# Ten resident tables split in two for float32r look-ups, and the slots of all samples in one array that the products read with a stride

## The chip, the cores and the metric

One core of one Trainium2 chip. The metric is the device time of one execution in microseconds (us), the median of the runs shown; less is better. Engines: PE is TensorE (PEld its weight loads), DVE is VectorE, ACT is ScalarE, POOL is GpSimd, SP is SyncE, which here only issues transfers.

## The reference

A recommendation model's tower for 512 samples. Each sample has 128 dense features and one row of 128 numbers from each of 26 tables, picked by an id. Eight tables have 1000 rows, nine have 1250, eight have 12500 and one has 125000. The 27 vectors of a sample give 351 products of pairs, and these with the dense features (twice) go through three layers:

```python
e = jnp.stack([tbl_0[ids[:, 0]], ..., tbl_25[ids[:, 25]]], axis=1)
combined = jnp.concatenate((dense[:, None, :], e), axis=1)
interactions = jnp.einsum('bfd,bgd->bfg', combined, combined)
z = jnp.concatenate((dense, interactions[:, iu, ju]), axis=1)
h = jnp.concatenate([z, dense], axis=1)
h = jnp.maximum(h @ W_top1 + b_top1, 0.0)
h = jnp.maximum(h @ W_top2 + b_top2, 0.0)
y = h @ W_top3
```

## The kernel before, in words

The work has two parts: the tables, and four tiles of 128 samples (`TILES`).

**Resident tables.** The eight tables of 1000 rows are loaded whole (`table`, eight rows on each of 128 partitions, 512 KB each) by SP, each behind its ids, broadcast to all partitions (`ids_i`, 256 KB). Their rows are found by matmul. ACT casts the ids to float16 (`ids_h`, L537). For each of eight rows k, DVE makes a bf16 `mask`, 1 where a sample's id is that partition's row k (`make_mask`, L430 to L434). The float32 table is taken as three bf16 parts: its upper half-words read in place, and those of `rest` (L449), and `low` (L454), the two subtractions of DVE. `look_up` on PE (L267 to L287) adds 3 x 8 matmuls, a part's row k by mask k, into a PSUM bank; ACT copies that into `known` (`keep`, L523). The order is a table by hand:

```python
LOOKUPS = [(0, 0, 4, 0), (1, 0, 4, 1), (2, 0, 4, 0), (3, 0, 4, 1), (4, 0, 3, 0), (5, 0, 3, 1), (6, 0, 2, 0),
           (7, 0, 2, 1),
           (6, 2, 3, 2), (7, 2, 3, 1), (4, 3, 4, 2), (5, 3, 4, 1), (6, 3, 4, 2), (7, 3, 4, 1)]
```

Each entry is table, first tile, end tile, bank. The first eight come ahead of the tiles and cover all samples for tables 0 to 3, three tiles for 4 and 5, two for 6 and 7. The other six, one tile each, lie between the tiles' work (`AFTER_PRODUCTS`, `AT_END`, `STRAIGHT`).

**Gathered tables.** The other 18 tables' rows come by indirect DMA on POOL (L260), 128 rows of one table per instruction, 72 in all, in five groups per tile, into `emb`, which holds two tiles; from tile 2 on a group waits until PE has turned that group two tiles back (`s_tr`, L258). PE transposes each to features by samples (`turn`, L289), and ACT or DVE copies the group into `xT` (`pack`).

**A tile.** `xT` holds, for a sample, its 27 slots side by side in a pitch of 32 (5 zero). ACT packs the known slots there too (`pack_known`, L513). `interact` (L324) runs 128 products in 32 rounds of four, one per 32-column strip of the array, each a float32 matmul (two instructions) of a sample's block by itself into `prod`. Half way the next tile's group 0 and half of the dense part (`dense_part`) are put between. Then `mlp` (L348): DVE transposes `prod` into `inter_s` in two instructions (L470), copies a wrap-around (L474) and picks; ACT picks the others (L560); three PE transposes (L361) and three copies give `pairs`. Layer 1 (L308), layer 2 (L385), layer 3 (L393) follow, with relus on ACT and DVE. The next tile's groups are turned in fixed gaps (`FILL`, L301). `keep_busy` (L313) is dummy matmuls, at the start and in the last tile.

PE, DVE and ACT each run one list in order; all waits are on semaphores. So an instruction that waits holds all that is behind it on its engine.

## Time and profile before

| | us |
|---|---|
| median of 3 runs | 114.78 |
| lowest, highest | 113.65, 116.64 |
| the profiled execution, whole | 115.18 |
| its span, first to last instruction | 113.4 |

The profile is one execution. Its times count from the span's start; the 1.78 us by which the whole is longer lie around the span. Busy shares are over the span. A chain of work is followed back from the last instruction; "issue" there is time in which the engine waited for nothing that the profile shows. Ends of matmuls are modelled, so their spacing tells more than their length.

### The profile page before, as it was taken

How to read it: one execution, taken by the hardware profiler on the slowest of the kernel's cores; microseconds unless marked ns; L12 is line 12 of the kernel's file. 1: busy time of each engine (PE TensorE's matmuls, PEld its weight loads, DVE VectorE, ACT ScalarE, POOL GpSimd, SP SyncE). 2: the span in 40 equal slices, each digit the busy share in tenths (PEclk: the TensorE clock that was granted, in tenths of full speed). 3: DMA queues.
4: the chain of work that ended last, by engine and by line, in shares of the span. 5: the costliest groups of instructions: out<-in, count | busy, mean ns of one | idle time of the engine just before them, and what ended most of it. 6: DMA issues, size and time to landing. Idle time of an engine off the chain costs nothing.

```text
span 113.4 us, 3801 instructions
## 1 busy us (share of the span) xinstructions
PE 101.3 (89%) x1680; PEld 78.1 (69%) x1680; DVE 58.3 (51%) x144; ACT 35.3 (31%) x73; POOL 71.2 (63%) x80
## 2 busy tenths in 40 slices
PE   4959999999999999989999979999599939929993
PEld 4923444444565997868988878988498829819990
DVE  0079999999999999927150251420053500105121
ACT  5032031220302757203682015940025172102031
POOL 7777776777777777777677777767776770000000
PEclk9999999999999999999999999999999985996799
DMA  2999999999922111121112111112221121000000
GB/s 47 208 390 394 387 379 379 379 360 238 262 80 59 49 46 52 52 68 54 46 51 71 52 52 55 61 54 54 64 56 48 46 68 30 0 6 6 0 0 1
DMA packets 6222, 13.33 MB, mean 118 GB/s; under 512 B 1758, under 2 KB 2270, under 8 KB 6206
## 3 DMA queue, kind: packets, MB, share of 16 engines
q1 hardware_dynamic: 3758, 8.36, 22.5%
q0 software_dynamic: 2304, 4.72, 14.0%
q8 instruction: 13, 0.21, 0.8%
q10 hardware_dynamic: 144, 0.01, 0.1%
q14 instruction: 3, 0.02, 0.1%
HBM read 13.08 MB, written 0.00 MB: 115 GB/s over the span
## 4 chain that ended last, share of the span: by engine, by line
DVE 27%; PE 27%; POOL 18%; issue 15%; DMA 7%; ACT 1%; POOLq 1%; SPq 0%; DVEq 0%
POOL emb L260 18%; DVE mask L432 16%; DVE rest L449 8%; PE bank L308 7%; PE prod L342 7%; DMA ids_i<-in_resident_ids 4%; PE prod L385 3%; DMA emb<-in_tbl,ids_sb 3%; DVE low L454 3%; PE bank L297 2%; PE prod L284 2%; PE bank L316 2%; PE bank L284 1%; POOLq L99 1%; PE bank L393 1%
## 5 line engine op out<-in xcount | busy, mean ns | idle before, releaser
L260 POOL DMA_INDIRECT emb<-in_tbl,ids_sb x72 | 69.1, 960 | 21.8 <-issue 21.2
L432 DVE TENSOR_SCALAR mask<-ids_h,col_sb 128x512 bf16<-128x512 f16 (+1 forms) x80 | 21.7, 349 | 5.5 <-ACT ids_h L537 5.5
L284 PE MATMUL prod<-mask,table 128*128 128x512 bf16 (+3 forms) x88 | 16.6, 338 | 1.4 <-DMA table<-in_tbl 1.4
L342 PE MATMUL prod<-xT 128*32 128x32 f32 x1024 | 13.1, 199 | 4.7 <-issue 4.4
L342 PEld LDWEIGHTS prod<-xT 128*32 128x32 f32 x1024 | 10.9, 109 | 7.0 <-issue 5.5
L284 PE MATMUL prod<-mask,rest 128*128 128x512 bf16 (+3 forms) x88 | 15.0, 317 | 0.0
L284 PE MATMUL prod<-mask,low 128*128 128x512 bf16 (+3 forms) x88 | 14.8, 314 | 0.3 <-DVE low L454 0.3
L284 PEld LDWEIGHTS prod<-mask,table 128*128 128x128 bf16 x88 | 8.4, 107 | 7.9 <-DMA table<-in_tbl 1.6
L470 DVE STREAM_TRANSPOSE inter_s<-prod 128x288 f32<-128x288 f32 (+1 forms) x8 | 4.6, 612 | 16.0 <-PE prod L342 14.3
L297 PE MATMUL bank<-ident,emb 128*128 128x128 f32 x72 | 10.8, 283 | 2.0 <-DMA emb<-in_tbl,ids_sb 1.9
L527 ACT COPY known<-prod 128x512 f32<-128x512 f32 (+3 forms) x10 | 4.6, 463 | 25.0 <-PE prod L284 25.0
L284 PEld LDWEIGHTS prod<-mask,rest 128*128 128x128 bf16 x88 | 8.1, 104 | 5.6 <-issue 0.5
L308 PE MATMUL bank<-pairs,w1p_sb 117*128 117x128 f32 x96 | 11.9, 282 | 0.0
L284 PEld LDWEIGHTS prod<-mask,low 128*128 128x128 bf16 x88 | 8.0, 103 | 5.6 <-DVE low L454 0.8
L308 PEld LDWEIGHTS bank<-pairs,w1p_sb 117*128 117x128 f32 x96 | 11.6, 200 | 0.0
L297 PEld LDWEIGHTS bank<-ident,emb 128*128 128x128 f32 x72 | 8.5, 147 | 2.8 <-issue 2.6
L454 DVE TENSOR_TENSOR low<-rest 128x1024 bf16<-128x1024 f32 (+1 forms) x9 | 9.9, 1104 | 0.7
L449 DVE TENSOR_TENSOR rest<-table 128x1024 f32<-128x1024 f32 (+1 forms) x9 | 10.1, 1126 | 0.0
L560 ACT COPY pairs_s<-inter_s 128x117 f32<-128x117 f32 x8 | 2.4, 295 | 23.3 <-DVE inter_s L470 23.3
L513 ACT COPY xT<-known 128x1024 f32<-128x1024 f32 (+1 forms) x4 | 8.4, 2112 | 0.0
L316 PE MATMUL bank<-ident 128*128 128x128 f32 x28 | 6.6, 418 | 1.5 <-POOL ident L248 1.5
L385 PE MATMUL prod<-h,w_sb 128*128 128x128 f32 x64 | 7.9, 276 | 0.0
(46 smaller groups left out, 80.9 us busy)
## 6 DMA issues: line engine op xcount, KB each, us to landing
table<-in_tbl SPq DMA_DIRECT2D x8, 512.0 KB, 9.8
ids_i<-in_resident_ids SPq DMA_DIRECT2D x8, 256.0 KB, 9.1
emb<-in_tbl,ids_sb POOLq DMA_INDIRECT x72, 2.5
w1p_sb<-in_w_pairs SPq DMA_DIRECT2D x1, 702.0 KB
w1d_sb<-in_w_dense SPq DMA_DIRECT2D x1, 512.0 KB, 15.7
w_sb<-in_w SPq DMA_DIRECT2D x1, 512.0 KB, 18.2
known<-in_dense_t SPq DMA_DIRECT2D x1, 256.0 KB, 15.1
ids_sb<-in_ids SPq DMA_DIRECT2D x1, 36.0 KB, 1.8
```

The lines of the kernel that those rows point to most:

```text
L260: nc.gpsimd.indirect_dma_start(out=emb[:, t % 2, f, :], out_offset=None, in_=gathered[f], in_offset=bass.IndirectOffsetOnAxis(ap=ids_sb[:, ...
L284: mm = nc.tensor.matmul(look_dst(n), src[:, k, :], mask[:, r % KEPT, k, samples], start=(part == 0 and k == 0), stop=(part == 2 and k == R ...
L297: mm = nc.tensor.transpose(t_bank[g][:, i * P:(i + 1) * P], emb[:, t % 2, f, :], ident[:])
L308: return nc.tensor.matmul(l1_bank[n // 2][:, (n % 2) * P:(n % 2 + 1) * P], weights[:, n * P:(n + 1) * P], x, start=(weights is w1_sum and ...
L316: nc.tensor.matmul(t_bank[0][:, 0:P], ident[:], ident[:], start=True, stop=True)
L342: mm = nc.tensor.matmul(prod[SLOT_PITCH * q:SLOT_PITCH * (q + 1), i, :], x, x, start=True, stop=True)
L385: mm = nc.tensor.matmul(l2_bank[m][:, 0:P], w2_sb[:, c, m * P:(m + 1) * P], h1[:, c, :], start=(c == 0), stop=(c == HID1 // P - 1))
L432: nc.vector.tensor_scalar(mask[:, r % KEPT, k, samples], ids_h[:, r % 2, samples], col_sb[0:part_rows, ROW_ID + k:ROW_ID + k + 1], None, A ...
L449: nc.vector.tensor_tensor(by_row(rest[:, r % KEPT, :])[:, ks], by_row(table[:, r, :])[:, ks], upper_halves(table[:, r, :])[:, ks], ALU.sub ...
L454: nc.vector.tensor_tensor(low[:, r % KEPT, ks], by_row(rest[:, r % KEPT, :])[:, ks], upper_halves(rest[:, r % KEPT, :])[:, ks], ALU.subtra ...
L470: nc.vector.transpose(blocks[:, rows, 0:MATMULS], prod[:, :, rows].rearrange("p j g -> p g j")).then_inc(s_blk, 1)
L513: nc.scalar.copy(slots(t, 0, n), known[:, 0:n, t * P:(t + 1) * P].rearrange("d f (q j) -> d q j f", q=QUADS)).then_inc(s_pack_known, 1)
```

## The change

- Ten tables are resident (two of 1250 rows more), in five pairs of equal size; 16 are gathered. Two raw pairs are held (`RAW_PAIRS`): SP loads pair 2 and later ones once the pair two before is split, and the dense features and weights go between pairs 1 and 2.
- A table is split in two float32r parts, `high` by an ACT copy and `low` by one DVE subtraction. A float32r mask covers both tables of a pair and all 512 samples (128x1024), in a ring of six. `look_up` takes a pair: for each row k, high and low of both tables, four matmuls of 512 columns. There are 4 x 8 + 10 = 42 such steps. Every look-up comes ahead of tile 0.
- `x` holds all 27 slots of all samples, slot by slot, [128, 27, 512]. Look-ups, dense features and gathered groups are written there contiguously. A product reads its sample's 27 elements with a step of 512 elements for both operands and writes 27 x 27. `known`, `xT`, its memset, and the packing of known slots are gone.
- Three banks instead of five take the transposed groups (`T_BANKS`). The products of a tile run in one piece; `after_products` has all of the dense part, then the rest with one group of the next tile in each of five gaps; `ready` waits for everything that the next products need.

The names of the new code are those of the diff:

```diff
-RESIDENT = 8
+RESIDENT = 10
 GATHERED = TABLES - RESIDENT
-GROUP = 4
-LOAD_GROUPS = [range(f, min(f + GROUP, GATHERED)) for f in range(0, GATHERED, GROUP)]
+LOAD_GROUPS = [range(0, 4), range(4, 8), range(8, 12), range(12, 15), range(15, 16)]
...
+T_BANKS = 3
+EMB_TILES = 2
+PAIRS = [(r, r + 1) for r in range(0, RESIDENT, 2)]
+RAW_PAIRS = 2
+SPLIT_PAIRS = 2
+MASKS = 6
...
-FILL = [[[0], [1], [2], [3, 4]]] * (TILES - 2) + [[[], [0, 1], [2], []]]
...
+EARLY_GROUPS = {0: [0], 1: [1], 2: [2], 3: [3], 4: [4]}
...
-        mask = sb("mask", [part_rows, KEPT, ROWS_PER_PART, BATCH], BF16)
-        known = sb("known", [D, 1 + RESIDENT, BATCH])
-        xT = sb("xT", [D, 2, MATMULS, QUADS, SLOT_PITCH])
+        table = sb("table", [P, RAW_PAIRS, 2, most * D])
+        high = sb("high", [P, SPLIT_PAIRS, 2, most * D], F32R)
+        low = sb("low", [P, SPLIT_PAIRS, 2, most * D], F32R)
+        ids_i = sb("ids_i", [P, 2, 2, BATCH], I32)
+        ids_h = sb("ids_h", [P, len(PAIRS), 2, BATCH], F16)
+        mask = sb("mask", [P, MASKS, 2, BATCH], F32R)
+        x = sb("x", [D, SLOTS, BATCH])
...
-        t_bank = [bank[3], bank[4], bank[5], bank[0], bank[1]]
+        l1_bank = [bank[0], bank[1]]
         pt_bank = [bank[2], half_bank[0], half_bank[1]]
-        l1_bank = [bank[0], bank[1]]
+        y_bank = bank[2]
+        t_bank = [bank[3], bank[4], bank[5]]
         l2_bank = half_bank
-        y_bank = bank[2]
-        look_bank = [half_bank[0], half_bank[1], t_bank[2]]
+        look_bank = [half_bank[0], half_bank[1], bank[0], bank[1]]
+        NL = len(look_bank)
...
-            for r in range(RESIDENT):
-                sp.dma_start(ids_i[:, r, :], resident_ids[r].partition_broadcast(part_rows)).then_inc(s_idb[r], 16)
-                sp.dma_start(table[:, r, :], resident[r].rearrange("(p k) d -> p (k d)", k=ROWS_PER_PART)
-                             ).then_inc(s_table[r], 16)
-            sp.dma_start(known[:, 0, :], dense_t).then_inc(s_dense, 16)
...
+            for b, (first, second) in enumerate(PAIRS):
+                if b == RAW_PAIRS:
+                    sp.dma_start(x[:, 0, :], dense_t).then_inc(s_dense, 16)
...
+                if b >= 2:
+                    sp.wait_ge(s_idh, b - 1)
+                sp.dma_start(ids_i[:, b % 2], resident_ids[first:second + 1].partition_broadcast(P)
+                             ).then_inc(s_idb[b], 16)
+                if b >= RAW_PAIRS:
+                    sp.wait_ge(s_low, 2 * (b - RAW_PAIRS) + 2)
+                for r in (first, second):
+                    sp.dma_start(raw(r), resident[r].rearrange("(p k) d -> p (k d)", p=P)).then_inc(s_table[r], 16)
...
-            for b in range(2):
-                nc.gpsimd.memset(xT[:, b, :, :, SLOTS:SLOT_PITCH], 0.0).then_inc(s_pad, 1)
             pool.wait_ge(s_ids, 16)
...
-                    src = [upper_halves(table[:, r, :]), upper_halves(rest[:, r % KEPT, :]), low[:, r % KEPT]][part]
-                    for k in range(ROWS_PER_PART):
-                        if part == 0 and first > 0 and r in LATE_MASKS:
-                            pe.wait_ge(s_late_mask, LATE_MASKS.index(r) * ROWS_PER_PART + k + 1)
-                        elif part == 0:
-                            pe.wait_ge(s_mask, r * ROWS_PER_PART + k + 1)
-                        elif k % (ROWS_PER_PART // 2) == 0:
-                            pe.wait_ge((s_rest, s_low)[part - 1], 2 * r + 1 + k // (ROWS_PER_PART // 2))
-                        mm = nc.tensor.matmul(look_dst(n), src[:, k, :], mask[:, r % KEPT, k, samples],
-                                              start=(part == 0 and k == 0),
-                                              stop=(part == 2 and k == ROWS_PER_PART - 1))
...
+            def look_up(b):
+                rs = PAIRS[b]
+                if b * 2 + 2 > NL:
+                    pe.wait_ge(s_known, 2 * b + 2 - NL)
+                n = n_rows[rs[0]]
+                for k in range(n):
+                    step = first_step[b] + k
+                    pe.wait_ge(s_mask, step + 1)
+                    if k == 0:
+                        pe.wait_ge(s_high, 2 * b + 2)
+                    for r in rs:
+                        for part in (high, low):
+                            if k == 0 and part is low:
+                                pe.wait_ge(s_low, r + 1)
+                            mm = nc.tensor.matmul(look_bank[r % NL][:, :], split(part, r)[:, k * D:(k + 1) * D],
+                                                  mask[:, step % MASKS, r % 2, :],
+                                                  start=(k == 0 and part is high),
+                                                  stop=(k == n - 1 and part is low))
+                    mm.then_inc(s_used, 1)
...
-                if t >= 1 and g in (3, 4):
-                    pe.wait_ge((s_h1_act, s_h1_dve)[g - 3], t)
-                if t >= 1 and g == 2:
-                    pe.wait_ge(s_known, AFTER_PRODUCTS[t - 1] + 1)
-                pe.wait_ge(s_gather[t % 2][g], (t // 2 + 1) * 16 * len(LOAD_GROUPS[g]))
+                if g >= T_BANKS:
+                    pe.wait_ge(s_pack[g - T_BANKS], t + 1)
+                elif t >= 1:
+                    pe.wait_ge(s_pack[g + T_BANKS if g + T_BANKS < NG else g], t)
+                pe.wait_ge(s_gather[t][g], 16 * len(LOAD_GROUPS[g]))
...
+            def products(t):
+                for i in range(MATMULS):
+                    for q in range(QUADS):
+                        sample = x[:, :, t * P + q * MATMULS + i]
+                        mm = nc.tensor.matmul(prod[SLOT_PITCH * q:SLOT_PITCH * q + SLOTS, i, 0:SLOTS],
+                                              sample, sample, start=True, stop=True)
+                mm.then_inc(s_prod, 1)
+            def ready(t):
+                for g in range(NG):
+                    pe.wait_ge(s_pack[g], t + 1)
+                if t >= 1:
+                    pe.wait_ge(s_h2_act, t)
+                    pe.wait_ge(s_h2_dve, t)
+                else:
+                    pe.wait_ge(s_known, RESIDENT)
+                    pe.wait_ge(s_dense, 16)
...
+            def after_products(t):
+                last = t + 1 == TILES
                 pe.wait_ge(s_w1sum, 1)
...
+                for n in range(HID1 // P):
+                    layer1(n, w1_sum, x[:, 0, t * P:(t + 1) * P], False)
+                if last:
                     keep_busy(BUSY_BEFORE_PAIRS)
-                if t in AFTER_PRODUCTS:
-                    look_up(AFTER_PRODUCTS[t])
+                else:
+                    turn(t + 1, 0)
                 for k in range(K_TILES):
...
-                fill(t, AFTER_LAYER1)
+                if not last:
+                    turn(t + 1, 2)
...
-                fill(t, AFTER_LAYER2)
+                if not last:
+                    turn(t + 1, 3)
...
+                if not last:
+                    turn(t + 1, 4)
+                    ready(t + 1)
...
-            for r in range(RESIDENT):
-                look_up(r)
-                for g in EARLY_GROUPS.get(r, ()):
+            for b in range(len(PAIRS)):
+                look_up(b)
+                for g in EARLY_GROUPS[b]:
                     turn(0, g)
+            ready(0)
             for t in range(TILES):
-                interact(t)
-                mlp(t)
...
-                dve.wait_ge(s_table[r], 16)
-                half = ROWS_PER_PART // 2
-                parts = [slice(0, half), slice(half, ROWS_PER_PART)] if r == 0 else [slice(0, ROWS_PER_PART)]
-                for ks in parts:
-                    nc.vector.tensor_tensor(by_row(rest[:, r % KEPT, :])[:, ks], by_row(table[:, r, :])[:, ks],
-                                            upper_halves(table[:, r, :])[:, ks], ALU.subtract
-                                            ).then_inc(s_rest, 2 // len(parts))
-                for ks in parts:
-                    dve.wait_ge(s_rest, 2 * r + (1 if ks.stop < ROWS_PER_PART else 2))
-                    nc.vector.tensor_tensor(low[:, r % KEPT, ks], by_row(rest[:, r % KEPT, :])[:, ks],
-                                            upper_halves(rest[:, r % KEPT, :])[:, ks], ALU.subtract
-                                            ).then_inc(s_low, 2 // len(parts))
+            for b, rs in enumerate(PAIRS):
+                if b >= SPLIT_PAIRS:
+                    dve.wait_ge(s_used, first_step[b - SPLIT_PAIRS + 1])
+                for k in range(n_rows[rs[0]]):
+                    step = first_step[b] + k
+                    if k == 0:
+                        dve.wait_ge(s_idh, b + 1)
+                    if step >= MASKS:
+                        dve.wait_ge(s_used, step - MASKS + 1)
+                    nc.vector.tensor_scalar(mask[:, step % MASKS], ids_h[:, b], float(k), None,
+                                            ALU.is_equal).then_inc(s_mask, 1)
+                    if k in (0, 1):
+                        r = rs[k]
+                        dve.wait_ge(s_high, r + 1)
+                        nc.vector.tensor_tensor(split(low, r), raw(r), split(high, r).bitcast(F32),
+                                                ALU.subtract).then_inc(s_low, 1)
...
+                if more:
+                    pack_group(t + 1, 0)
                 dve.wait_ge(s_ptr, t * K_TILES + 3)
                 nc.vector.tensor_copy(pairs[0:K_PAIRS, 2, :], pt_bank[2][0:K_PAIRS, 0:P]).then_inc(s_pair_dve, 1)
...
+            def keep(b):
+                act.wait_ge(s_used, first_step[b] + n_rows[2 * b])
+                for r in PAIRS[b]:
+                    nc.scalar.copy(x[:, 1 + r, :], look_bank[r % NL][:, :]).then_inc(s_known, 1)
+            def split_pair(b):
+                n = n_rows[2 * b]
+                at = OFFSET + offsets.index(n)
+                act.wait_ge(s_idb[b], 16)
+                nc.scalar.activation(ids_h[:, b], ids_i[:, b % 2], ACT.Identity, bias=col_sb[:, at:at + 1]
+                                     ).then_inc(s_idh, 1)
+                if b >= SPLIT_PAIRS:
+                    act.wait_ge(s_used, first_step[b - SPLIT_PAIRS + 1])
+                for r in PAIRS[b]:
+                    act.wait_ge(s_table[r], 16)
+                    nc.scalar.copy(split(high, r), raw(r)).then_inc(s_high, 1)
...
```

On DVE, at the start of the tables, the program before is (masks of one table, then `rest` in L449 and `low` in L454):

```order
L432 TENSOR_SCALAR mask<-ids_h,col_sb 128x512 x8
L449 TENSOR_TENSOR rest<-table 128x512 x2
L454 TENSOR_TENSOR low<-rest 128x512 x2
L432 TENSOR_SCALAR mask<-ids_h,col_sb 128x512 x8
L449 TENSOR_TENSOR rest<-table 128x1024
L454 TENSOR_TENSOR low<-rest 128x1024
```

And now, where the rows are the first pair and the first mask and subtraction of the second:

```order
L381 TENSOR_SCALAR mask<-ids_h 128x1024
L386 TENSOR_TENSOR low<-table,high 128x1024
L381 TENSOR_SCALAR mask<-ids_h 128x1024
L386 TENSOR_TENSOR low<-table,high 128x1024
L381 TENSOR_SCALAR mask<-ids_h 128x1024 x7
L386 TENSOR_TENSOR low<-table,high 128x1024
```

One subtraction per table stands where two stood, each behind the mask of its pair's row 0 or 1; a mask now has 1024 elements.

On PE, the first tile before, from its first dense part (L308 with `known`) to layer 1 (`pairs`):

```order
L308 MATMUL bank<-known,w_sum 128x128 x2
L342 MATMUL prod<-xT 32x32 x64
L297 MATMUL bank<-ident,emb 128x128 x4
L308 MATMUL bank<-known,w_sum 128x128 x2
L342 MATMUL prod<-xT 32x32 x64
L284 MATMUL bank<-mask,table 128x128 x8
L284 MATMUL bank<-mask,rest 128x128 x8
L284 MATMUL bank<-mask,low 128x128 x8
L361 MATMUL bank<-ident,pairs_s 117x128
L297 MATMUL bank<-ident,emb 128x128 x4
L361 MATMUL prod<-ident,pairs_s 117x128 x2
L308 MATMUL bank<-pairs,w1p_sb 128x128 x12
```

The same stretch now, where L255 is `turn`, L275 the products, L261 `layer1` and L310 the pair transposes:

```order
L275 MATMUL prod<-x 27x27 x128
L261 MATMUL bank<-x,w_sum 128x128 x4
L255 MATMUL bank<-ident,emb 128x128 x4
L310 MATMUL bank<-ident,pairs_s 117x128
L255 MATMUL bank<-ident,emb 128x128 x4
L310 MATMUL prod<-ident,pairs_s 117x128 x2
L261 MATMUL bank<-pairs,w1p_sb 128x128 x12
```

The 128 products stand together, the dense part and group 0 moved behind them, and the 24 look-up matmuls are gone from here.

## Rows read from the trace of the kernel before

**Rows 1.** The page: the span, and each engine's busy time.

```profile
span 113.4 us, 3801 instructions
PE 101.3 (89%) x1680; PEld 78.1 (69%) x1680; DVE 58.3 (51%) x144; ACT 35.3 (31%) x73; POOL 71.2 (63%) x80
```

**Rows 2.** The chain that ended last: start us, us, engine, tile and line.

```profile
16.04 2.56 DVE mask L432 x8
18.60 1.20 DVE rest L449
...
36.03 1.65 DVE mask L432 x8
...
50.97 1.45 PE bank L284 x24
...
64.10 0.94 POOL emb L260
...
92.82 3.61 DMA emb<-in_tbl,ids_sb
...
97.59 2.24 PE prod L342 x155
99.83 2.18 issue
...
102.34 0.64 PE bank L308 x4
```

**Rows 3.** The gathers' line (ns min/median/max, first and last start), then the timeline's second gather.

```profile
L260 POOL DMA_INDIRECT emb<-in_tbl,ids_sb x72: 940/944/1364, 3.0 to 92.8; - x72
```

```profile
4.38 0.94 POOL L260 DMA_INDIRECT emb<-in_tbl,ids_sb  x1 [0.30 <-issue]
```

**Rows 4.** The timeline at the start: start us, us, instruction, idle before and releaser.

```profile
5.65 0.62 ACT L537 CAST ids_h<-ids_i 128x512 f16<-128x512 int32 x1 [3.00 <-DMA ids_i<-in_resident_ids]
...
7.08 3.59 PE L284 MATMUL prod<-mask,table 128*128 128x512 bf16 x8 [1.35 <-DMA table<-in_tbl]
...
8.03 0.62 ACT L537 CAST ids_h<-ids_i 128x512 f16<-128x512 int32 x1 [1.76 <-DMA ids_i<-in_resident_ids]
```

**Rows 5.** Groups with shapes apart: busy us, mean ns of one, idle before.

```profile
L432 DVE TENSOR_SCALAR mask<-ids_h,col_sb 128x512 bf16<-128x512 f16 x48 | 15.1, 386 | 5.5 <-ACT ids_h L537 5.5
...
L454 DVE TENSOR_TENSOR low<-rest 128x1024 bf16<-128x1024 f32 x7 | 8.6, 1225 | 0.7
...
L527 ACT COPY known<-prod 128x512 f32<-128x512 f32 x4 | 2.3, 586 | 15.5 <-PE prod L284 15.5
...
L454 DVE TENSOR_TENSOR low<-rest 128x512 bf16<-128x512 f32 x2 | 1.3, 680 | 0.0
...
L527 ACT COPY known<-prod 128x128 f32<-128x128 f32 x2 | 0.5, 266 | 2.4 <-PE prod L284 2.4
```

**Rows 6.** The timeline, two runs of matmuls on TensorE.

```profile
12.39 1.89 PE L284 MATMUL prod<-mask,low 128*128 128x512 bf16 x8
...
58.34 0.82 PE L297 MATMUL bank<-ident,emb 128*128 128x128 f32 x6
```

**Rows 7.** The masks of one table, 512 and then 256 samples wide: ns min/median/max.

```profile
L432 DVE TENSOR_SCALAR mask<-ids_h,col_sb x8: 334/345/543, 16.0 to 18.3; 128x512 bf16<-128x512 f16 x8
```

```profile
L432 DVE TENSOR_SCALAR mask<-ids_h,col_sb x8: 280/281/401, 36.0 to 37.4; 128x256 bf16<-128x256 f16 x8
```

**Rows 8.** The timeline of tile 0, from its products to those of tile 1.

```profile
45.76 1.86 PE L342 MATMUL prod<-xT 128*32 128x32 f32 x128
...
51.57 0.30 ACT L560 COPY pairs_s<-inter_s 128x117 f32<-128x117 f32 x1 [5.65 <-DVE inter_s L470]
...
53.12 0.48 PE L361 MATMUL prod<-ident,pairs_s 128*117 128x128 f32 x2
...
53.44 2.84 PE L308 MATMUL bank<-pairs,w1p_sb 117*128 117x128 f32 x24
...
61.56 1.62 PE L342 MATMUL prod<-xT 128*32 128x32 f32 x112
```

289 lines of the change are left out of this document (88 added, 201 removed).

## The prediction

> **What bounds the kernel now.** I read the page first [rows 1]: TensorE is busy 89% of 113.4 us, VectorE 51%, GpSimd 63%. A share over the whole span names no limit, so the chain that ended last came next [rows 2]. It falls into four stretches. Until about 44 us it runs on VectorE: eight masks, the subtraction `rest`, then the subtraction `low` and the next table. From 45.8 to 64 us it runs on TensorE. From 64.1 to 92.8 us it is nothing but GpSimd's gathers, one every 1.25 us (0.94 and 0.30 us of issue). From 92.8 us it is the last gather's landing (3.61 us), then the last tile on TensorE from 97.6 us, and the output.
>
> GpSimd's own rows [rows 3] show that pace from the first gather at 2.98 us (it lasts longer, so the second starts at 4.38) to the last at 92.8 us: 72 gathers. So before has two limits in a row: VectorE until the tables are looked up, then gathers until the last tile's rows are there. The change takes work from the second and rewrites the first. The question is what the first then costs and how fast the tiles follow.
>
> **Gathers.** 64 instead of 72: 62 x 1.25 after 4.38 puts the last at about 81.9 us, landing 3.6 later, by 85.5. The 8 x 1.25 = 10.0 us are a gain only if the last tile can start earlier. The memset of the pad goes too, before the first gather; I count nothing for it, since the gathers also need the indices' landing.
>
> **Start of the tables.** Index casts of two tables start on ACT at 5.65 and 8.03 us, with 0.77 MB between their landings [rows 4]: 0.32 MB/us. Now the first index load is two tables' (0.52 MB), then two tables of 0.52 MB. The indices are there at 5.65 + 0.26/0.32 = 6.5 us, the tables at 8.1 and 9.7. ACT takes 0.586 us for 512 elements and 0.266 for 128 [rows 5], 0.83 ns per element, so a cast or high split of 1024 takes 0.62 + 512 x 0.83 ns = 1.05 us. The second high is ready at 10.75 us. VectorE has the second mask at about 11.0 and the second `low` at 12.2. TensorE's look-up starts at 10.75 after idling since the warm-up; before, too, the first matmuls after the warm-up went slowly: eight of 512 columns took 3.59 us, where eight later took 1.89 [rows 4, 6]. That costs the first two steps a microsecond or so, which VectorE's second `low` and next masks hide.
>
> **VectorE, the tables.** Before, eight 512-sample masks take 2.56 us and eight of 256 take 1.65 us [rows 2]. The 512 ones last 334 / 345 / 543 ns (least, median, most) [rows 7]: from the mean of 386 [rows 5], two in eight are stretched by 0.2 us. Without them 2.16/8 = 0.27 us each. The medians for 512 and 256 differ by 64 ns [rows 7], 0.25 ns per element, which leaves 0.14 us fixed. Now a mask has 1024 elements and a 4-byte output, which no row shows. Twice the bf16 price is 0.50 ns per element; half of the subtraction's slope, (1225 - 680)/512 = 1.064 ns [rows 5], is 0.53. That gives 0.65 to 0.69; I take 0.66 us. The full slope would give 1.24 us, the upper end; a bf16-like pace, 0.39 us, the lower. The stretch of 0.2 us comes about once per gather, so 1.05 of every 1.25 us is left: 0.66 becomes 0.78.
>
> The Trainium skill (SBUF — State Buffer, Who interferes with whom) says that VectorE in a two-port mode and GpSimd lock each other out fully. The trace agrees that masks are stretched; it shows gathers at an unchanged 1.25 us. By the rule the loser could also be GpSimd: a rival below.
>
> One subtraction per table remains: 1.20 us by the chain's step at 18.60 [rows 2], 1.47 for 1280 elements. The sums `rest` (8 x 1.20) are gone, but ten tables are now masked over all samples, 42 steps. A pair of 8 steps costs 8 x 0.78 + 2 x 1.20 = 8.64 us. From 12.2: six masks 4.7 (16.9), three pairs 25.9 (42.8), the last pair's opening of two masks and two `low` 4.5 (47.3).
>
> **TensorE, the tables.** 168 matmuls of 512 columns in float32r. bf16 ones take (1.89 - 0.38)/7 = 0.216 us [rows 6]. I take the same. The upper end is a plain float32 pace: six float32 transposes of 128 columns in 0.82 us are 0.109 us each [rows 6], so 0.43 us for 512. Below 0.216 no row reaches. At 0.216 a step of four is 0.864 us and a pair 6.9, plus four transposes 0.44: under VectorE's 8.64. So VectorE sets the pace up to 47.3, and there TensorE catches its limit: the rest of the first step 0.2, nine steps 7.8, end at 55.3 us. In a sentence that the sum doesn't need: the Trainium skill (FP8 and Floating Point Precision, TensorE Precision Notes) has full float32 as four passes and a reduced reading truncated to one narrower format, which would make 0.216 us of a float32r matmul and leave the sum as it is, where four passes would make 0.86; no row here shows a float32r one.
>
> Then ACT keeps the last two banks, 2 x 0.586, and copies the last group, 0.27; with two handovers 1.7 us. Products start at 57.0, where before they start at 45.76 [rows 8]: 11.2 us later. Every product of tile 0 now waits for all ten tables; before, six look-ups of one tile each lay later, beside the tiles.
>
> **The tiles.** The packing of the known slots and the kept look-ups go; in before they lie beside TensorE's work, so nothing is counted but the look-ups' own two times 24 matmuls per tile, 1.45 us each by the chain's step at 50.97 [rows 2]. The products of tile 3, uninterrupted, start at 97.6, run for 2.24 us, then stand for 2.18 us of issue with nothing waited for, and end at 102.34: 4.8 us [rows 2]. The new products are always uninterrupted, so I take 4.8 for each tile. Bounds: 2.3 us without the stand, and 7.0 if reading a sample with a stride doubles the moving part. The strided reading of 27 elements, 2048 bytes apart, has no row; both ends are kept.
>
> After the products of tile 0 (the chain leaves them at 50.97 us [rows 2]) I follow its rows [rows 8]. The first pick is done at 51.87; TensorE fills the wait with the dense part 0.9 and a group 0.44 instead of 24 look-up matmuls. The second and third pair transposes at 53.12 stand where they stood, since `wrap` leads to them. Layer 1 is 24 instructions from 53.44, to 56.2. A group 0.44, layer 2's 16 instructions at the same 0.11 each, 1.8, three transposes 0.33, to 58.8. Layer 3 waits for h2 of VectorE (58.95) and ends at 59.3; one transpose, its copy on VectorE (some 0.3), and the next products at about 60.1. That is 9.1 us from end to start. A tile costs 4.8 + 9.1 = 13.9, where before tile 0 to 1 is 45.76 to 61.56, 15.8, and the three tiles together take 51.8, up to 97.6. After the last products I take before's own tail, 102.34 to 113.4: 11.06 us.
>
> **Sum.** 57.0 + 3 x 13.9 + 4.8 + 11.06 = 114.6 us of span. The profiled execution took 115.18 us for a span of 113.4, 1.78 outside; so 116.3 us. The profiled execution lies 0.4 above the median of 114.78, so 116.3 may be half a microsecond high. In words: 11.2 us lost before the first products; 10.1 won back, since three tiles take 41.7 instead of 51.8; some 4 of it are the look-ups and joints inside the tiles, the rest tile 3's wait for gathers. The gathers, landed by 85.5, aren't needed until tile 3's groups turn at some 89 to 98 us.
>
> **The rivals.**
> (A) VectorE isn't held, 0.66 per mask: then a pair costs it 7.7 us, near TensorE's 7.35, and the tables end near 50.3, giving 111. For it: only two in eight masks are stretched. Against: the stretch comes with gathers, which run throughout. If the issue stands of the products shrink too, 107.
> (B) Slower: reading by stride doubles the products' time on TensorE. Four tiles by 2.2 us: 125. It decides once a product pair costs over some 19 ns, the pace at which the stands already hold it (4.8 us/256). For it is that no row has such a step; against, that the stands may cover it wholly. The Trainium skill (SBUF — State Buffer, Specifications (TRN2)) says that full bandwidth needs at least two hits per 16-byte line; every element here is on a line of its own, so that page speaks for B, and no run here shows it yet.
> (C) Masks at one element per cycle, 1.24 us: 12.2 + 40 x 1.24 + 10.1 + 0.9 = 72.8 for the end of the tables, 17.5 later: 134.
> (D) float32r at the float32 pace: 41 steps of 1.73 us from 12.4, with transposes and the rest 85.2: 146. For it, 4-byte columns move at half the bf16 pace in every row. Against: a float32 matmul takes two such instructions (24 of them for layer 1's 12), a transpose that must carry all bits one; an operation that keeps fewer bits should cost less than either.
> (E) Long masks starve GpSimd: at 1.25 + 0.66 us per gather for 46 us, 24 instead of 37 gathers are made, 16 us late. The last lands near 102, tile 3 starts near 103: 121. Against: the gathers' even pace [rows 3].
>
> **How the numbers follow.** Forecast 0.42 (its own range 111 to 121), A 0.20, B 0.15, C 0.08, D 0.10, E 0.05. The likeliest is 116.3 us. The range 108 to 134 takes in A, B, C and E; D is left out with a little of A's lower end. Changes within 2% (112.5 to 117.1) are about what a measurement of this kernel can't tell from none. Faster: most of A, a tenth of the forecast and some for stands that shrink, 0.24. Same: nearly half of the forecast, a bit of A and E, 0.28. Slower: the rest, B, C, D and part of the forecast, whose terms were mostly rounded up from waits that could add, 0.48.
>
> **What would show it.** Masks of 128x1024 starting every 0.66 us with a stretched one per gather; float32r matmuls 0.216 us apart; tables ended near 55 us and products near 57; 4.8 us per products; gathers 1.25 us apart, landed by 86 us, with nobody waiting. The chain should show VectorE until 47 us and TensorE after, and no GpSimd. It is wrong if masks start over 1.0 us apart, matmuls 0.43 apart, products last over 6 us, or tile 3 waits for a gather; and wrong on the other side if the tables end near 50 us.

## The result

The changed kernel takes 120.3 us, median of 10 runs (118.73 to 120.78), against 115.01 us (113.65 to 117.07) for the kernel before: a ratio of 1.048, with an interval of 1.042 to 1.055. It is slower. The medians are over all runs; the ratios with their intervals leave out executions that ran slower than the rest of their kernel. The forecast was 116.3 us: the time lies in its range, 4.0 us above it, and the kernel lost 5.3 us of span where 1.2 were forecast.

The profiled execution took 120.46 us. Its page, against [rows 1]:

```profile
span 118.7 us, 3352 instructions
...
PE 105.7 (89%) x1504; PEld 93.8 (79%) x1504; DVE 56.4 (47%) x95; ACT 36.9 (31%) x70; POOL 69.2 (58%) x70
```

There are 449 instructions fewer, and TensorE is busy 4.4 us longer with 176 matmuls fewer. Each must cost more, or a costlier kind has come in. The chain tells where, against [rows 2] (start us, us, engine, tile, line):

```profile
11.41 13.10 DMA table<-in_tbl
...
28.70 6.87 PE prod L241 x29
...
36.00 7.29 PE bank L241 x32
...
43.62 9.21 PE prod L241 x40
...
54.46 6.44 PE prod L275 x182
...
70.08 6.47 PE prod L275 x172
...
85.60 3.13 PE prod L275 x85
88.73 0.47 issue
89.20 3.29 PE prod L275 x97
92.49 0.43 issue
...
93.32 1.11 PE bank L261 x8
...
102.41 6.40 PE prod L275 x174
108.81 1.09 PE bank L261 x8
```

Two things are to be seen. (An engine stands, below, when it has no work for a time that the profile calls "issue".) From 28.70 us to the end TensorE is in the chain almost throughout; GpSimd, which held 28 us of it before, is gone. And the products of a tile (line 275) last 6.44, 6.47, 7.72 and 6.40 us, 27.0 in all, where I had 4.8 each, 19.2 in all. The issue stand of 2.18 us in [rows 2] is nearly gone: two of 0.47 and 0.43 are left. The instructions are slower, and they fill the time in which the engine had none to run.

The groups, against [rows 3, 5] (busy us, mean ns of one, idle before and releaser):

```profile
L219 POOL DMA_INDIRECT emb<-in_tbl,ids_sb x64 | 68.6, 1071 | 20.5 <-issue 18.9 <-DMA ids_sb<-in_ids 1.3 <-PE bank L255 0.3
...
L275 PE MATMUL prod<-x 128*27 128x27 f32 x1024 | 26.2, 293 | 4.6 <-DVE x L367 2.2 <-ACT x L427 1.5 <-issue 0.9
...
L427 ACT COPY x<-bank 128x512 f32<-128x512 f32 x6 | 3.6, 598 | 0.0
```

The 1024 product matmuls are busy 26.2 us, 25.6 ns each. The same group of the kernel before, in a row not shown ahead:

```profile
L342 PE MATMUL prod<-xT 128*32 128x32 f32 x1024 | 13.1, 199 | 4.7 <-issue 4.4
```

That is 12.8 ns each, and 4.4 us of issue where there are 0.9 now. The gathers, 944 ns in the median before [rows 3], last 1017 now, 1071 in the mean. VectorE's timeline in one pair of tables:

```profile
28.56 4.66 DVE L381 TENSOR_SCALAR mask<-ids_h 128x1024 fp32r<-128x1024 f16 x7
33.14 1.21 DVE L386 TENSOR_TENSOR low<-table,high 128x1024 fp32r<-128x1024 f32 x1
...
36.01 4.66 DVE L381 TENSOR_SCALAR mask<-ids_h 128x1024 fp32r<-128x1024 f16 x7
```

From 28.56 us to the `low` at 33.14 seven masks start, 0.65 us each in the mean. They are not alike. The view of their line in that stretch (ns min/median/max), and three gathers of GpSimd's timeline:

```profile
L381 DVE TENSOR_SCALAR mask<-ids_h x7: 674/687/816, 28.6 to 32.5; 128x1024 fp32r<-128x1024 f16 x7
...
31.09 1.02 POOL L219 DMA_INDIRECT emb<-in_tbl,ids_sb x1 [0.30 <-issue]
...
33.74 1.43 POOL L219 DMA_INDIRECT emb<-in_tbl,ids_sb x1 [0.30 <-issue]
...
41.19 1.70 POOL L219 DMA_INDIRECT emb<-in_tbl,ids_sb x1 [0.30 <-issue]
```

By the trace these masks start 0.60 and 0.73 us apart in turn: about one mask per gather is stretched, by 0.13 us. The gathers give way too: 1.02 us beside masks, 1.43 and 1.70 where they overlap a `low` (33.14, 40.59), 0.94 in the median once the masks are done. A pair takes 36.01 - 28.56 = 7.45 us, without a pause. TensorE's timeline near the start shows the float32r matmuls:

```profile
12.09 0.63 PE L241 MATMUL prod<-mask,high 128*128 128x512 f32 x1
12.52 0.63 PE L241 MATMUL prod<-mask,low 128*128 128x512 f32 x1
...
14.01 0.40 PE L241 MATMUL prod<-mask,low 128*128 128x512 f32 x1
14.24 0.40 PE L241 MATMUL prod<-mask,high 128*128 128x512 f32 x1
```

The first eight start some 0.43 us apart; from 13.78 us on it is 0.23. The trace's first record of the granted clock, 1.00, begins at 13.74 us; where it has no record a view shows 1.00 as well, so the clock of the eight is not shown. A whole pair of 32 takes 7.29 us in the chain, 0.228 each.

### The profile page after: what moved, and what is told of

Read it like the earlier page. It is cut to its first block, busy times and chain, and to the rows that moved or that the text cites. A ratio compares the mean times of both kernels' runs of the same rounds, so it can differ in the third digit from the quotient of the medians.

```text
span 118.7 us, 3352 instructions
## 1 busy us (share of the span) xinstructions
PE 105.7 (89%) x1504; PEld 93.8 (79%) x1504; DVE 56.4 (47%) x95; ACT 36.9 (31%) x70; POOL 69.2 (58%) x70
## 3 DMA queue, kind: packets, MB, share of 16 engines
q0 software_dynamic: 2048, 4.20, 11.7%
## 4 chain that ended last, share of the span: by engine, by line
PE 70%; DMA 16%; DVE 6%; ACT 3%; issue 2%; SPq 1%; ACTq 0%
PE prod L275 22%; DMA table<-in_tbl 16%; PE prod L241 14%; PE bank L261 13%; PE prod L337 6%; PE bank L241 6%; PE bank L255 5%; DVE low L386 4%; ACT high L445 2%; PE bank L345 2%; DVE mask L381 1%; PE bank L268 1%; ACT x L432 1%; PE prod L310 1%; DVE x L367 1%
## 5 line engine op out<-in xcount | busy, mean ns | idle before, releaser
L219 POOL DMA_INDIRECT emb<-in_tbl,ids_sb x64 | 68.6, 1071 | 20.5 <-issue 18.9
L381 DVE TENSOR_SCALAR mask<-ids_h 128x1024 fp32r<-128x1024 f16 x42 | 28.3, 730 | 8.0 <-ACT ids_h L439 8.0
L275 PE MATMUL prod<-x 128*27 128x27 f32 x1024 | 26.2, 293 | 4.6 <-DVE x L367 2.2
L275 PEld LDWEIGHTS prod<-x 128*27 128x27 f32 x1024 | 25.6, 212 | 5.6 <-issue 5.6
L241 PE MATMUL prod<-mask,high 128*128 128x512 f32 x52 | 21.6, 415 | 4.5 <-DVE mask L381 4.5
L241 PE MATMUL prod<-mask,low 128*128 128x512 f32 x52 | 21.4, 411 | 0.4 <-DVE low L386 0.4
L241 PEld LDWEIGHTS prod<-mask,high 128*128 128x128 f32 x52 | 10.4, 201 | 6.8 <-issue 4.8
L386 DVE TENSOR_TENSOR low<-table,high 128x1024 fp32r<-128x1024 f32 (+1 forms) x10 | 12.7, 1269 | 0.9 <-ACT high L445 0.9
L241 PE MATMUL bank<-mask,high 128*128 128x512 f32 x32 | 12.7, 396 | 0.0
L241 PE MATMUL bank<-mask,low 128*128 128x512 f32 x32 | 12.5, 390 | 0.0
L445 ACT CAST high<-table 128x1024 fp32r<-128x1024 f32 (+1 forms) x10 | 10.7, 1098 | 2.2 <-DMA table<-in_tbl 2.1
L261 PE MATMUL bank<-pairs,w1p_sb 117*128 117x128 f32 x96 | 11.4, 276 | 0.0
L261 PEld LDWEIGHTS bank<-pairs,w1p_sb 117*128 117x128 f32 x96 | 11.0, 192 | 0.0
L255 PE MATMUL bank<-ident,emb 128*128 128x128 f32 x64 | 10.3, 275 | 0.0
L255 PEld LDWEIGHTS bank<-ident,emb 128*128 128x128 f32 x64 | 7.7, 141 | 1.2 <-issue 0.7
```

Of the source, the lines that this page charges most:

```text
L219: nc.gpsimd.indirect_dma_start(out=emb[:, t % EMB_TILES, f, :], out_offset=None, in_=gathered[f], in_offset=bass.IndirectOffsetOnAxis(ap=i ...
L241: mm = nc.tensor.matmul(look_bank[r % NL][:, :], split(part, r)[:, k * D:(k + 1) * D], mask[:, step % MASKS, r % 2, :], start=(k == 0 and ...
L255: mm = nc.tensor.transpose(group_bank(g)[:, i * P:(i + 1) * P], emb[:, t % EMB_TILES, f, :], ident[:])
L261: return nc.tensor.matmul(l1_bank[n // 2][:, (n % 2) * P:(n % 2 + 1) * P], weights[:, n * P:(n + 1) * P], x, start=(weights is w1_sum and ...
L275: mm = nc.tensor.matmul(prod[SLOT_PITCH * q:SLOT_PITCH * q + SLOTS, i, 0:SLOTS], sample, sample, start=True, stop=True)
L381: nc.vector.tensor_scalar(mask[:, step % MASKS], ids_h[:, b], float(k), None, ALU.is_equal).then_inc(s_mask, 1)
```

## The experiments

The kernel before took, on the same chips, 114.87 us (runs with a1 to a4), 113.65 (b1 to b4) and 115.53 (c1 to c3, d1). A label beginning with a is about the products' reading, b about the front and the arrangement, c and d about a version that is better.

### Reading a sample with a step (a1 to a4)

The question was what the 27 elements, 2048 bytes apart, cost on TensorE, for the weights and for the moving operand. a1 reads 27 neighbours for both; the counts and shapes of all instructions stay, and only the data of the products are others than the sample's.

```
...
+s = q * MATMULS + i
+at = t * P + 4 * (s % 25)
+near = x[:, s % SLOTS, at:at + SLOTS]
-matmul(..., sample, sample, ...)
+matmul(..., near, near, ...)
```

> The changed kernel, but each product reads 27 neighbouring elements of the array (of its own tile, one slot, starting on a 16-byte boundary) for both operands instead of 27 elements 512 apart; so the products are not those of the reference. In the changed kernel a tile's products take 6.2 to 6.5 us from first to last, one instruction every 24 to 25 ns. Theory S (the read with a step of 512 elements sets the pace): the instructions go back to some 9 ns as before the change, stands for instruction supply come back, and a tile's products take 2.4 to 4.8 us; the whole falls by 6 to 10 us, to 110 to 114. Rival W (27-wide blocks, or writing 27 of 32 columns, set the pace): 6.2 us and 120 us stay. Rival I (instruction supply): 6.2 us stay as well.

a2 does it for the weights only (`near, far`), a3 for the moving operand only (`far, near`). Both products are then of other data too.

> As a1_near_both, but only the stationary operand (the weight load) reads neighbours; the moving one keeps its step of 512. Wrong products again. S with the moving side as the limit: 6.2 us per tile stay. S with the weight load as the limit: falls to 2.4 to 4.8 us. S with both in a row (each pays its share): some 4.3 us.

> As a1_near_both, but only the moving operand reads neighbours; the weight load keeps its step of 512. Moving side the limit: 2.4 to 4.8 us per tile. Weight load the limit: 6.2 us stay. Both in a row: some 4.3 us.

a4 reads both with a step of four elements, `x[:, s % SLOTS, t*P:t*P + 4*SLOTS:4]`, so that each element lies 16 bytes from the next; its products are of other data as well.

> Both operands read with a step of 4 elements (16 bytes) inside one slot of their tile; wrong products. If it is enough for the slow pace that no two elements share 16 bytes, 6.2 us per tile as with 512. If the slow pace comes of the long step of 2048 bytes, 2.4 to 4.8 us.

The products' group in each of the four, in that order:

```profile
L278 PE MATMUL prod<-x 128*27 128x27 f32 x1024 | 12.3, 196 | 13.6 <-issue 9.5 <-DVE x L370 2.1 <-ACT x L430 1.5
```

```profile
L278 PE MATMUL prod<-x 128*27 128x27 f32 x1024 | 18.0, 250 | 9.8 <-issue 6.2 <-DVE x L370 2.1 <-ACT x L430 1.5
```

```profile
L278 PE MATMUL prod<-x 128*27 128x27 f32 x1024 | 18.1, 223 | 9.7 <-issue 6.0 <-DVE x L370 2.2 <-ACT x L430 1.5
```

```profile
L276 PE MATMUL prod<-x 128*27 128x27 f32 x1024 | 16.8, 230 | 10.5 <-issue 6.9 <-DVE x L368 2.1 <-ACT x L428 1.5
```

Busy time over 1024 gives 12.0 ns for an instruction without a step, 17.6 with a step for the moving operand alone, 17.7 for the weights alone, 25.6 for both, and 16.4 for both at 16 bytes. So either operand's step costs 5.6 to 5.7 ns, both together 13.6, more than the sum of the two, and the 16 bytes' step a third of that, 4.4. (Busy time holds the end of every burst; the starts of single instructions lie 9, 16, 16, 24 and 14 ns apart, which gives the same shares.) That settles what the products' pace comes from: the way the operands are read. It is not the 27-wide shape, which a1 keeps.

It does not settle the kernel's time. Issue time grows as busy time falls: 26.2 and 0.9 us in the changed kernel, 12.3 and 9.5 in a1. From the chains, a tile's products last 4.69, 5.08, 7.43 and 5.10 us in a1 (22.3), 24.2 in a2, 24.1 in a3 and 23.6 in a4, against 27.0. Of 13.9 us saved in instructions, 4.7 arrive. And a1 took 122.21 us in the median (119.55 to 123.27) where 110 to 114 had been expected of it. a2 and a3 took 119.11 and a4 118.86, in one execution each. That is within the changed kernel's own 118.73 to 120.78, so on the whole time they can't be told from it. Their tiles, 5.0 to 5.9 us and 7.4 to 7.9 in tile 2, lie beside the figures expected of them, which left out the stands.

What ends a stand the chain doesn't say, but the trace does. The page lists a queue `q8 instruction`; it brings 16 KB at a time, 12 times in the changed kernel and in a1. Each of the five long stands in a1's products ends 1.4 to 1.5 us after such a transfer has landed (us):

| a1 | tile 0 | tile 1 | tile 2 | tile 2 | tile 3 |
|---|---|---|---|---|---|
| transfer landed | 59.33 | 74.76 | 87.97 | 91.58 | 107.11 |
| products go on | 60.70 | 76.19 | 89.33 | 93.06 | 108.58 |

The long stands in the products of a2, a3, a4, b2 and b4 end 1.2 to 1.6 us after a landing too, and so does that of before in [rows 2] (landed 100.58, on at 102.01). So TensorE most likely stands for want of instructions. No run moved these transfers by themselves, so it is a reading of the times, not a proof.

The profiled execution of a1 took 122.45 us. Its chain tells where the time went:

```profile
89.33 1.26 PE prod L278 x83
90.59 2.47 issue
...
93.38 2.01 PE bank L261 x8
```

Behind a stand of 2.47 us the eight dense matmuls take 2.01 us instead of 1.11, and four transposes 0.85 instead of 0.44. The view by windows has the clock of that stretch (us, then busy time and count of each engine, granted clock, DMA share, GB/s):

```profile
93.00:101.00 8.00, 7.94 (x57) 7.88 (x57) 2.93 (x7) 2.23 (x7) 0.00 (x0) 0.68 0.01 2
```

0.68 is a mean over parts at 2.4 and at 1.2 GHz: the record has 0.5 from 91.37, within the stand, to 98.20 us. The changed kernel has 1.00 there. From the end of tile 2's products to those of tile 3 a1 takes 11.35 us, the changed kernel 9.09: 2.3 us lost to the clock. Its tail takes 10.8 instead of 9.9, and its front started 2.9 us later in this execution, since the third pair's first table landed at 27.40 us instead of 24.52. 2.9 - 4.7 + 0.6 + 2.3 + 0.9 = 2.0 us more, and the spans are 120.6 and 118.7. (0.6 is an issue stand between tiles 0 and 1.) The 2.9 us at the front have nothing to do with the edit. Without them this execution would be 0.9 us shorter than the changed kernel's, and a1's quickest, 119.55 us, of which there is no profile, is as long as the changed kernel. So undoing the step takes 4.7 us off the products, and stands and a clock that falls behind them take most of that back.

### The front (b1 and b3)

In the chain above, a table landing at 24.5 us holds the third pair. My theory was that the 2 MB of weights and dense part in front of it on the queue delay the front; the rival, that TensorE's 168 matmuls are its length and the landing is covered anyway. b1 issues the weights one pair later (`if b == RAW_PAIRS + 1:`).

> The changed kernel with one move on SP: the dense features and the three weight loads (1.95 MB) are issued behind pair 2's tables instead of ahead of them. In the changed kernel's profile pair 2's first table is landed only at 24.5 us, the chain runs through it and VectorE's low to TensorE at 28.7 us, and in another execution through 27.4 us to 31.6. Theory: that load holds the tables back by 1 to 4 us, differently from run to run; then the tables end near 52 us (52.8 before the move), the whole falls by 1 to 3 us and the runs agree better. Rival (TensorE's 168 matmuls are the limit anyway): under 0.5 us.

It took 121.93 us (121.57 to 122.69), 1.071 times the kernel before (1.061 to 1.080), and its chain is

```profile
11.76 9.69 PE prod L241 x32
...
55.74 3.67 PE prod L275 x101
```

The DMA has left the chain behind 10.55 us, and TensorE runs from 11.76 us to 54.11 without a wait. Nothing is won: the products start 1.3 us later than in the changed kernel. There was hardly anything to win, since in the changed kernel TensorE had its previous matmul at 27.90 us and went on at 28.70, 0.6 late. And in this execution the second table's `high` started at 10.57 us instead of 9.06, so the first matmul at 11.76 instead of 10.25; ten matmuls started 0.43 us apart (granted clock 0.66 over 9 to 19 us) where the changed kernel has eight. Against the profiled execution of the changed kernel the theory fell: its front is as long as TensorE's matmuls. But in a1's execution, whose front is the same program, the table landed at 27.40 us and the products started 2.9 us later. A late landing can hold the front; what b1's move would do then no run shows.

b3 leaves out the low part of every table (`for part in (high,):`), so half of the look-up's matmuls; the values of the resident slots are those of `high` alone.

> The changed kernel with the matmuls of the low part left out (the subtraction is still made), so the looked-up rows keep only their upper bits. Halves TensorE's work for the tables. Theory: VectorE is only some 3 us behind TensorE as a limit (it runs without a pause from 28.6 to 49.3 us), so the tables end near 49.8 us instead of 52.8 and the whole falls by 3 us, to some 117. Rival (TensorE alone is the limit): tables end near 41 us, the whole falls by 12.

It took 118.36 us in one execution. The products start at 53.28 us, 1.2 earlier, though 84 matmuls of 0.228, 19 us of TensorE, are gone:

```profile
39.41 2.73 DVE mask L381 x4
42.13 1.40 DVE low L386
...
45.59 6.06 PE prod L241 x19
...
53.28 5.75 PE prod L275 x163
```

The tables end at 51.65 us, where 49.8 had been expected. Masks and subtractions are the chain up to 45.6 us. So VectorE stands right behind TensorE: 7.45 us a pair beside 7.29 + 0.44. To shorten the front, both must lose work.

### Another arrangement (b2), and one pass instead of two (b4)

b2 puts the samples outside, so that a product reads neighbours and computes the same; the copies now write with a step of 28 elements, and the dense part has an array of its own.

```
-x = sb("x", [D, SLOTS, BATCH])
+x = sb("x", [D, BATCH, 28])
...
-sample = x[:, :, t * P + q * MATMULS + i]
+sample = x[:, t * P + q * MATMULS + i, 0:SLOTS]
...
-nc.scalar.copy(x[:, 1 + r, :], ...)
+nc.scalar.copy(x[:, :, 1 + r], ...)
```

> The changed kernel with the array laid out sample by sample (pitch 28), so that a product reads 27 neighbours, as before the change; everything else stays, and the copies into the array now write with a step (dense features land apart and are copied in by ACT). Computes the reference. Theory from a1: pace of products 9 ns instead of 24, stands for instructions in their place, 4.5 to 5 us per tile and 7.2 for tile 2 instead of 6.2 and 7.5; the clock falls after long stands; copies cost 0.1 to 0.2 us more each. So the whole changes by less than 2%: 117 to 121. Rival (the stride costs its full 15 ns per instruction, 3.9 us a tile): 105 to 108.

```profile
L276 PE MATMUL prod<-x 128*27 128x27 f32 x1024 | 13.0, 196 | 13.7 <-issue 8.1 <-DVE x L367 2.6 <-ACT x L427 2.4
...
L427 ACT COPY x<-bank 128x512 f32<-128x512 f32 x6 | 7.2, 1207 | 0.0
```

The products read nearly as quickly as in a1, 12.7 ns each, and stand nearly as long (8.1 us of issue against 9.5). The copies, which I had expected to cost 0.1 to 0.2 us more, cost 0.6 more: 1207 ns for 512 elements instead of 598. The time, 122.67 us (119.33 to 123.85), is no better than that of the changed kernel. The price of the step had moved from the reader to the writer, and stands and a falling clock came back as in a1 (granted clock 0.971 in the quickest execution, 0.90 to 0.93 in the three others).

b4 asks what the products cost with half of the instructions: a float32 product is two weight loads and two matmuls, a bf16 one is one of each. It reads the upper halves of 27 neighbouring words as bf16, so its products are of other data.

> As a1_near_both (27 neighbours, wrong products), but both operands are read as bf16 (the upper half-words), so a product is one weight load and one matmul instead of two of each: 256 instructions a tile instead of 512. Theory: with neighbours the supply of instructions sets the time, so a tile's products take half of a1's 4.5 to 5 us: 2.3 to 2.6, tile 2's 7.2 falls too. Rival (the array sets it, the stands being of another kind that comes once per tile): still 2 us or more of stands, 3.5 us or more.

```profile
L279 PE MATMUL prod<-x 128*27 128x27 bf16 x512 | 5.6, 181 | 6.0 <-DVE x L371 2.2 <-issue 1.9 <-ACT x L431 1.5
```

105.12 us in one execution. A tile's products take 1.5, 1.7, 3.5 and 1.2 us by the chain; 2.3 to 2.6 had been expected. Busy time and issue both fall, to 5.6 and 1.9 us. The least that 256 matmuls of a tile took in any run is 4.5 us (b2's tile 3); 128 take 1.2. The transfers on `q8 instruction` fall from 12 to 8, and one stand of over a microsecond is left, in tile 2. b4 changes the type along with the number of instructions, and no run parts the two.

### Towards a better version (c1, c2, c3, d1)

b4 said: one matmul for a product instead of two. float16 keeps more bits than bf16, so c1 is b2 with `x = sb("x", [D, BATCH, 32], F16)`, rounded by the copies that are there anyway; the products are of the sample, rounded to float16. c2 is the changed kernel with the array in float16 and the samples inside, read with a step as before:

```
-x = sb("x", [D, SLOTS, BATCH])
+x = sb("x", [D, SLOTS, BATCH], F16)
+dense = sb("dense", [D, BATCH])
...
-sp.dma_start(x[:, 0, :], dense_t)
+sp.dma_start(dense[:], dense_t)
...
+nc.scalar.copy(x[:, 0, :], dense[:])
```

c3 is c1 without the low part of the tables. d1 is the kernel before with `xT` in float16, nothing else.

> b2_by_sample with the array in float16 (pitch 32): the 27 vectors of a sample are rounded to 11 bits before their products, and a product is one weight load and one matmul, 256 instructions a tile. Dense features in layer 1 stay float32. Theory (512 instructions a tile are the cost of the products, by the stride's pace or by the stands): as b4, 1.0 to 1.5 us a tile and some 3 for tile 2, tables to 56 us, span 103 to 106, 105 to 108 in all, faster than both kernels. Rival (b4 was short only since its wrong data or bf16 reads were cheap): 112 or more.

> As c1_half_by_sample, but with the changed kernel's layout slot by slot, so a product reads with a step of 512 elements (1024 bytes). Tells what the stride costs where instructions are not scarce. Theory (7.5 ns per instruction for each operand read with a step, whatever the type): pace 23 to 24 ns, 3.0 us a tile, 1.7 over c1, so some 6 us over c1. Rival (the step's cost goes by passes over the data, half of float32's): 16 ns, 2 us a tile, 3 to 4 us over c1. Second rival (hidden): as c1.

> c1_half_by_sample with the low part left out altogether, subtraction and matmuls, so a looked-up row keeps float32r's upper bits (it is rounded to float16 in the array anyway). TensorE's tables take half, VectorE's 42 masks of 0.66 us and the landing of the tables are left. Theory: tables end near 40 us, and then the 64 gathers are the limit again: last gather at 87 to 88, landing 91, products of tile 3 at 92 to 93, span 103 to 105, so no more than 2 us below c1 although the tables take 14 us less. Rival (TensorE is the one limit to the end): span near 90.

> The kernel before with the packed array xT in float16 and nothing else: products of one weight load and one matmul there too. Tells how much of c1's gain is the products' alone, without the change. Theory (before waits for its last gather, landed at 96.4): tiles 0 to 2 gain nothing in the end, only tile 3's products shrink by some 3.5 us and the clock holds: 110 to 111.5. Then c1 against d1 is what the change is worth with short products, 3 to 6 us for it, where with float32 products it was 5 us against it. Rival (TensorE's tiles were the limit of before): 104.

c1 took 121.61 us (121.27 to 124.64), 1.062 times before (1.049 to 1.074), and c3 117.52 (113.56 to 120.83). Both missed, for a reason that I hadn't thought of. c1's copies, then its chain:

```profile
L427 ACT CAST x<-bank 128x512 f16<-128x512 f32 x6 | 16.1, 2675 | 0.0
L367 DVE CAST x<-bank 128x512 f16<-128x512 f32 x6 | 14.6, 2430 | 0.4 <-PE bank L256 0.4
```

```profile
65.00 4.60 ACT x L432 x2
...
70.40 1.22 PE prod L276 x126
```

A copy of 512 elements of two bytes, written 64 bytes apart, takes 2675 ns. ACT keeps ten such banks in the front, so the products start at 70.40 us instead of 54.46, and inside the tiles VectorE's copies are in the chain. The products themselves take 1.2 us, as b4 had it.

c2 took 107.03 us (106.32 to 107.12), 0.934 times before (0.925 to 0.943): the best of all. Its products, then its chain:

```profile
L276 PE MATMUL prod<-x 128*27 128x27 f16 x512 | 9.0, 234 | 4.8 <-DVE x L367 2.2 <-ACT x L427 1.5 <-issue 1.2
```

```profile
54.42 2.19 PE prod L276 x113
...
64.33 0.94 POOL emb L220
...
88.08 2.44 DMA emb<-in_tbl,ids_sb
...
91.66 2.16 PE prod L276 x112
```

The step is still there: 17.6 ns for an instruction, where the neighbours of c1 and c3 take 10.0 and 11.3, so 6.3 to 7.6 ns more, about half of float32's 13.6 (and at 1024 bytes instead of 2048). That is the pace of the first rival in c2's expectation, though c2 is 14.6 us under c1 and not 3 to 4 over it, because of c1's copies. But there are 512 instructions, and a tile's products take 2.19, 2.13, 3.53 and 2.15 us, 10.0 in all, 17.0 less than in the changed kernel. The first three tiles save 12.8 us of it, and 10.8 come through to the start of tile 3's products (91.66 instead of 102.41): from 64.33 us to 88.08 the chain is gathers again, as in [rows 2]. (The dense part behind tile 3's products takes 1.96 us here; the granted clock is 0.5 from 92.18 to 95.60.)

d1 took 110.86 us (110.61 to 110.87), 0.968 times before (0.960 to 0.976), as expected.

```profile
L342 PE MATMUL prod<-xT 128*32 128x32 f16 x512 | 5.7, 182 | 2.0 <-issue 1.6 <-ACT xT L520 0.4
```

So the same change, made to a kernel whose products are float16, is 107.03 against 110.86 us, 3.5% quicker; made to one with float32 products it is 4.8% slower. The last tile's products start at 91.66 us in c2 and at 96.46 in d1; both wait for gathers there, and c2 has eight fewer. In the changed kernel TensorE is the limit behind the front. Nobody waits for a gather there, so eight fewer count for nothing.

## Why the prediction was right and where it was not

By its own steps, in span: 57.0 + 19.2 + 27.3 + 11.06 = 114.6 forecast, 54.46 + 27.03 + 27.32 + 9.89 = 118.7 measured.

**Products, 19.2 us forecast, 27.0 measured.** This is the step that failed: "I take 4.8 for each tile", which puts the strided reading at nothing, hidden in the stands. Rival B had the mechanism. Its 7.0 us to a tile was 6.4 to 6.5 in three of the four. The two causes can be parted by a1: with neighbours a tile takes 4.69 to 5.10 us, so 4.8 was a sound reading for three tiles, and 7.43 for tile 2, whose longer stand I had not seen in one tile's rows. 22.3 - 19.2 = 3.1 us are that; 27.0 - 22.3 = 4.7 are the step. The bound of 19 ns was the right test, though it is for one of the 256 matmuls (4.8 us over 256) and not for a "product pair"; 25.6 ns fails it. What was missing is that the price falls on both operands. The Trainium skill (SBUF — State Buffer, Specifications (TRN2)) speaks of two hits per 16-byte line for full bandwidth; the runs agree in the direction and go beyond it: at a step of 16 bytes, already one hit to a line, an instruction costs 4.4 ns more, at 2048 bytes 13.6.

**Start of the products, 57.0 forecast, 54.46 measured.** I had 0.66 us for a mask and 0.78 with the stretch. The stretch came, about once per gather, but it is 0.13 us and not 0.2, and a mask without it costs 0.60. So the mean is 0.65, and that it meets the price I had put on an unstretched mask is luck. VectorE's pair is 7.45 instead of 8.64. Rival A has the number, not the mechanism: it said that VectorE isn't held. Float32r matmuls cost 0.228 instead of 0.216, 2 us over 168, so that TensorE with 7.73 a pair became the limit; b1 and b3 show it is one by a little. The tables end at 52.83, between A's 50.3 and my 55.3. (By the steps of my own sum A comes to 51.5, not 50.3: 12.2 + 3.96 + 3 x 7.68 + 4.26 + 8.0.) C and D (slower masks, float32 pace) are excluded by the timelines.

**Gathers, last at 81.9 us forecast, 89.6 measured.** In [rows 7] only the masks are stretched; beside long masks the gathers are too: 1071 ns in the mean, up to 1700, the longest of them beside a `low`, which the forecast had not priced. That is near rival E's mechanism, at less than half its size (7.7 us late instead of 16), and nobody waited: TensorE wants the last group only at 101 us. The forecast that no GpSimd is in the chain holds; the pace behind it does not.

**Between the tiles, 9.1 us forecast, 9.18, 9.05 and 9.09 measured.** Right as worked out from [rows 8].

**Tail, 11.06 us forecast, 9.9 measured.** I had copied before's tail. That one ran partly at the lower clock. Layer 1 of its last tile in before, the window behind its last products (busy time and count of each engine, then the granted clock), and layer 1 in d1, the same code with float16 products:

```profile
105.61 3.13 PE bank L308 x24
```

```profile
102.34:106.43 4.09, 4.09 (x22) 4.09 (x23) 1.97 (x5) 1.02 (x4) 0.00 (x0) 0.58 0.02 4
```

```profile
101.73 2.68 PE bank L308 x24
```

The record has 0.5 from 103.01 to 106.43 us in before, behind the stand of 2.18 us, and d1 has 1.00 there; its tail takes 9.7 us. The changed kernel's products end without a stand, and its tail has 1.00 throughout.

So the measured balance is 8.7 us lost before the first products and 3.9 won back up to tile 3's (11.2 and 10.1 forecast), then 1.65 lost in tile 3's products and 1.2 won in the tail: +5.3 of span. Against the forecast the products are 7.8 us over, the front 2.5 and the tail 1.2 under. That the sign came out is luck. Had the products cost the 19.2 us forecast, the other measured parts would give 54.46 + 19.2 + 27.32 + 9.89 = 110.9 us, less than before's 113.4: the kernel is slower through the term that failed.

Tile 2's products last longest in every float32 version of the changed kernel but b3. In a1 two instruction transfers end in stands there (87.97 and 91.58 us) and one in each other tile. b3 has 168 instructions fewer on TensorE ahead of the tiles, 11 transfers, no stand over 0.4 us and four nearly even tiles (6.4 to 6.7); that the shift of the transfers does it is likely, not shown. Open is how the price grows between steps of 4 and 512 elements; a step of two was not tried.

## What to carry to other kernels

Where an engine runs hundreds of small instructions, read two numbers of their group, busy time and issue time: a dearer instruction first eats the issue time, and a cheaper one gives it back (13.9 us saved, 4.7 won in a1). Where the issue time goes with the landing of instruction transfers, fewer instructions are the better saving. A rearrangement that packs nothing moves the step to somebody; price both the reader's and the writer's side of it before choosing. A mean that meets a forecast can hide two errors: look at the single instructions. And ask what limits the stretch in which work is removed: eight gathers fewer were worth nothing behind a TensorE-bound front and tiles, and went with a last tile 4.8 us earlier once a product was one matmul.

## What the runs showed of the hardware

- The supply of instructions has a pace of its own. 256 float32 product matmuls with as many weight loads take 4.7 to 5.1 us in a tile, 7.4 in tile 2, though busy for 3 (a1); 128 bf16 ones take 1.2 to 1.7, 3.5 in tile 2 (b4). The long stands end 1.2 to 1.6 us after a 16 KB transfer on the queue `q8 instruction` has landed (a1 to a4, b2, b4).
- A stand of 2.47 us on TensorE, behind another of 1.81, was followed by work at half the pace: eight dense matmuls in 2.01 us instead of 1.11, the granted clock 0.68 over 8 us (a1). Behind stands of 1.75 and 1.50 us in the same tile they took 1.09 (a2).
- Written with a step, a copy of 512 elements takes 1207 ns (float32, 112 bytes, b2) and 2675 ns (float16, 64 bytes, c1) on ACT against 598; on VectorE 1100 and 2430 ns against 680.
- Beside gathers about one long float32r mask per gather (17 of 42) is stretched, from 0.60 to 0.73 us from start to start, and the gathers too: from 0.94 to 1.02 us beside masks, to 1.43 and 1.70 beside a subtraction of two float32 arrays. With short bf16 masks it is the masks, 334 to 543 ns, and the gathers' median stays at 944 [rows 3, 7].
